# Query parts copied on the chip and a shorter context store, in a four-layer transformer kernel

## The chip, the cores and the metric

The kernel runs on one core of a Trainium2 chip. A core has TensorE (PE; its weight loads are shown apart as PEld), VectorE (DVE), ScalarE (ACT), GpSimd (POOL) and SyncE (SP), each with an instruction queue of its own that runs in order, and 16 DMA engines that all queues share. The metric is device time in microseconds, the median of several executions. One execution is also taken with the hardware profiler, and all views below are of that one.

## The reference

Four layers run one after the other on x of shape [8, 512, 256]; each adds to its input. The change lies in the first, an attention with 16 heads of 16 channels and relative positions:

```python
q = split_heads(hidden_states @ Wq + bq)          # k and v likewise
scores = einsum('bhqd,bhkd->bhqk', q, k) / scale
pos_k = (rel_embeddings @ Wk + bk)                # 128 positions
c2p = take_along_axis(einsum('bhqd,hpd->bhqp', q, pos_k), c2p_pos, -1)
p2c = swapaxes(take_along_axis(einsum('bhkd,hpd->bhkp', k, pos_k), p2c_pos, -1))
probs = softmax(scores + (c2p + p2c) / scale, axis=-1)
ctx = einsum('bhqk,bhkd->bhqd', probs, v)
out = layer_norm(ctx @ Wo + bo + hidden_states)   # with scale and bias
```

Behind it come a feed-forward layer, a second attention and a mixture of experts, which the change leaves as they are.

## The kernel before

A first stage (to about 150 us of the span) normalizes x, projects it to q, k and v, and splits each float of q and k into three bf16 parts that add up to it (parts 0, 1, 2, from the largest to the smallest). The parts lie in DRAM in `q_stack_d` and `k_stack_d`. A product of two floats is then six products of parts: a stack of 6 x 16 = 96 rows, six rows of parts of 16 channels each, is multiplied in one matmul. `Q_ORDER` and `K_ORDER` say which part stands in which of the six rows. Two of the six rows of `q6` hold parts that two other rows hold as well; before the change each of the six is loaded from DRAM. `k6` has six more rows, for keys far away.

The attention stage (about 150 to 1355 us) runs 128 units. A unit is one head, one half of the batches (four batches, j = 0 to 3) and one tile t of 128 queries; four units with one head and one half make a group, and use one of four slots of `q6` and `k6`. `each_step` writes the order out by hand: sixteen steps (w = 0 to 15) form the body of a loop, and step w works on several units at once. For each j, PE does the scores of unit w, the table of products with positions `table_a` of unit w + 3 (`A_LEAD`), the transposes of the probabilities of unit w - 1, `table_b` of unit w + 4 (`B_LEAD`), and at j = 1 the product with v of unit w - 2. ACT and DVE copy the tables out of PSUM into `a_stage` and `b_stage`. From there SP stores them in DRAM (`c2p_d`, `p2c_d`, L704 and L709) and reads them back with a skew (`read_skewed`, L671), which picks for every pair of query and key the column of its distance. The columns that are constant beyond a distance are not read but filled by POOL (L745) from end columns that it copied out of the stages (L771).

SP's order in a step is: p2c reads for unit w + 2 (four DMAs, after the POOL fill), c2p reads for unit w + 1 (four), one quarter of the loads of the next but one group (`load_quarter`: w % 4 = 0 loads key rows 0 to 2, 1 loads key rows 3 to 5 and the far rows, 2 and 3 load three query rows each; each row is 16 partitions of 4 KB), the position tables of the next head in every eighth step, the store of `a_stage`, the store of `b_stage`, and, in w % 4 = 1, the store of the context of the group that ended two steps before (L715). POOL's order is: in every eighth step the copy of v, the p2c fill, the c2p fill, then the copies of the end columns as the stages become ready.

PE waits for all 13 loads of a group (`GROUP_LOADS`) at the first `table_b` and `table_a` of the group. `table_b` reads keys alone and comes one step earlier than `table_a`, which reads queries. The first `table_a` of a group falls into a step with w % 4 = 1, its first `table_b` into one with w % 4 = 0.

The context: PE multiplies the probabilities by v and by a block of 16 ones, so that of 32 rows per batch 16 hold the context and 16 the sum of the row, 16 times the same. ACT copies the 128 rows to `ctx_raw`, and all 128 are stored. The next stage reads the sums back, inverts them and scales the context.

Of the kernel before, what the change touches and what calls it, by code (L numbers as in the profile page):

```python
# [14 lines left out]
P = 128  # L15
# [49 lines left out]
def build(nc, a, out, taps=None):  # L65
# [8 lines left out]
    with whole:  # L74
# [35 lines left out]
        ctx_d = dram("ctx_d", [H, B, 2 * D, S], F32)  # L110
# [94 lines left out]
        Q_ORDER, K_ORDER = (0, 1, 2, 0, 1, 0), (0, 0, 0, 1, 1, 2)  # L205
        def load_quarter(eng, r, h, half, slot, done):
# [3 lines left out]
            for row in range(r % 2 * STACK // 2, (r % 2 + 1) * STACK // 2):  # L210
                eng.dma_start(stack[row * D:(row + 1) * D, slot], stack_d[ds(h * D, D), order[row], tokens]).then_inc(done, 16)
# [9 lines left out]
        with ExitStack() as st:  # L221
# [42 lines left out]
            with nc.Block() as block:  # L264
                @block.sync
                def _(sp):
# [12 lines left out]
                    for b in range(B):  # L279
# [9 lines left out]
                        if b == B - 3:  # L289
# [5 lines left out]
                            for r in range(TPB):  # L295
                                load_quarter(sp, r, 0, 0, 0, first_loaded)
# [11 lines left out]
                    sp.wait_ge(first_loaded, 16 * (2 * STACK + 3))  # L308
# [286 lines left out]
        with ExitStack() as st:  # L595
# [10 lines left out]
            group_loaded = [sem(f"group_loaded{s}") for s in range(4)]  # L606
# [49 lines left out]
            GROUP_LOADS = 16 * (2 * STACK + 1)  # L656

            with nc.Block() as block:
                @block.sync
                def _(sp):  # L660
# [12 lines left out]
                    def step(i, w):  # L673
# [17 lines left out]
                        if is_unit(i, w) and is_unit(*ahead(i, w, 2 * TPB)):  # L691
                            slot = (w // TPB + 2) % 4
                            load_quarter(sp, w % TPB, 2 * i + w // 8 + 1, (w // TPB) % 2, slot, group_loaded[slot])
                        if isinstance(i, int) and i < 0:
                            load_quarter(sp, w % TPB, 0, 1, 1, group_loaded[1])
# [15 lines left out]
                        if is_unit(ic, wc) and wc % TPB == TPB - 1:  # L711
# [3 lines left out]
                            sp.dma_start(ctx_d[ds(2 * ic + g // 2, 1), (g % 2) * HB:(g % 2 + 1) * HB]  # L715
                                         .rearrange("h b m s -> (h b m) s"), ctx_raw[:, g % 2]
                                         ).then_inc(ctx_written[g % 2], 16)
                        if isinstance(i, int) and BODY * i + w == UNITS - 1:
                            sp.wait_ge(ctx_written[0], 16 * UNITS // TPB // 2)
                            for u in range(2):  # L720
                                for c in range(CC):
                                    heads = slice(c * H // CC, (c + 1) * H // CC)
                                    for dest, rows in ((ctx_in, slice(0, D)), (rsum_in, slice(D, 2 * D))):
                                        sp.dma_start(dest[:, u, c], ctx_d[heads, u:u + 1, rows, :]
                                                     .rearrange("h b d s -> h (b d) s")).then_inc(first_ctx_loaded[u], 16)
                    each_step(sp, step)
                    for g in range(2):
                        sp.wait_ge(ctx_written[g], 16 * UNITS // TPB // 2)
# [3 lines left out]
                def _(pool):  # L732
                    def copy_v(h, par):
                        pool.tensor_copy(v_h[:, par, :, 0:D], v_all[:, :, ds(h * D, D)]).then_inc(v_copied, 1)

# [1451 lines left out]
```

## Time and profile before

| | |
|---|---|
| median of the runs | 2640.88 us (3 runs, 2638.2 to 2650.49) |
| profiled execution | 2643.6 us |
| its span | 2641.9 us, 47029 instructions |
| PE, DVE, ACT, POOL busy | 73%, 62%, 38%, 34% of the span |
| mean granted clock of TensorE | 0.86 |
| DMA packets | 456.38 MB, 289895 packets |

The page gives one execution. A line of busy tenths cuts the span in 40 slices of 66 us, each digit the busy share of its slice in tenths. In the lists, "idle before" is the time an engine stood still just before instructions of a group, and what ended it. A timeline row has the start, the busy time, the engine, the line of the kernel, the operation, the tiles and the number of instructions merged into it. "SPq" is SP issuing DMAs: its time is that of the issue, not of the transfer.

### The profile page before, as it was taken

What the parts mean: (1) busy time and instruction counts of PE and PEld (TensorE: products, weight loads), DVE (VectorE), ACT (ScalarE), POOL (GpSimd) and SP (SyncE); (2) the same over time, 40 slices, a digit from 0 to 9 for tenths busy, and PEclk for the clock granted to TensorE, in tenths of its full rate; (3) what the DMA queues carried; (4) which work ended last, traced back from release to release, by engine and by line L of the source; (5) the groups of instructions that cost most, each with busy time, mean ns of one, the idle gap of its engine ahead of it and who ended that gap; (6) DMA issues with size and microseconds to landing.
All of it is one profiled execution on the core that took longest, in us unless ns stands there. A gap on an engine that the chain in (4) does not pass through costs nothing. (4 is left out here: it accounts for less than half of the span.)

```text
span 2641.9 us, 47029 instructions
## 1 busy us (share of the span) xinstructions
PE 1933.6 (73%) x13556; PEld 1436.1 (54%) x13557; DVE 1626.0 (62%) x3985; ACT 998.6 (38%) x2034; POOL 896.8 (34%) x1079
## 2 busy tenths in 40 slices
PE   6867777777777778777759999785624438999952
PEld 3436666566566656566646666543413416887631
DVE  8946666666666666566666555258774794444444
ACT  3435555555555555455523233233201103333100
POOL 4112222222222222223222222027753005555576
PEclk9978889898988898888879999886765558999986
DMA  4579999999989899899953120000000144456544
GB/s 149 186 246 273 282 274 290 271 283 271 290 268 287 258 291 280 266 276 282 280 166 99 34 79 0 0 0 0 1 0 27 40 191 136 154 154 147 121 130 124
DMA packets 289895, 456.38 MB, mean 173 GB/s; under 512 B 38464, under 2 KB 224880, under 8 KB 289680
## 3 DMA queue, kind: packets, MB, share of 16 engines
q1 hardware_dynamic: 273360, 411.34, 51.6%
q0 software_dynamic: 16320, 42.39, 6.6%
q8 instruction: 108, 1.77, 0.3%
q14 instruction: 107, 0.88, 0.1%
HBM read 236.65 MB, written 216.92 MB: 172 GB/s over the span
## 5 line engine op out<-in xcount | busy, mean ns | idle before, releaser
L935 DVE CUSTOM_DVE_ANT_0 probs<-bank,c2p 128x512 f32<-128x512 f32 x512 | 351.6, 687 | 421.1 <-PE bank L832 217.3
L893 ACT ACTIVATE probs<-probs,neg_max 128x512 f32<-128x512 f32 x512 | 371.3, 725 | 73.4 <-DVE neg_max L935 72.9
L908 ACT COPY a_stage<-bank 128x320 f32<-128x320 f32 (+1 forms) x512 | 211.8, 414 | 417.4 <-PE bank L801 406.7
L944 DVE COPY probsT<-bank 128x512 f32<-128x512 f32 x512 | 351.1, 686 | 12.0 <-PE bank L842 11.3
L842 PE MATMUL bank<-ident,probs 128*128 128x128 f32 x2048 | 335.1, 289 | 1.0 <-ACT probs L893 0.9
L813 PE MATMUL bank<-tab,k 96*128 96x320 bf16 (+1 forms) x512 | 164.9, 322 | 199.9 <-DVE b_stage L887 155.0
L842 PEld LDWEIGHTS bank<-ident,probs 128*128 128x128 f32 x2048 | 276.6, 152 | 12.8 <-issue 1.8
L771 POOL COPY end_c2p<-a_stage 128x4 f32<-128x4 f32 (+1 forms) x128 | 24.8, 194 | 746.4 <-ACT a_stage L908 592.5
L2125 POOL DMA_INDIRECT p_x_tile<-y_d,p_token x160 | 152.5, 953 | 281.9 <-POOLq L1826 162.1
L832 PE MATMUL bank<-ident,p2c 128*128 128x128 f32 x1280 | 247.3, 294 | 0.0
L827 PE MATMUL bank<-k,q 96*128 96x384 bf16 (+1 forms) x512 | 166.3, 325 | 90.2 <-DMA p2c<-p2c_d 62.9
L813 PEld LDWEIGHTS bank<-tab,k 96*128 96x128 bf16 x512 | 52.3, 102 | 262.4 <-DVE b_stage L887 212.5
L745 POOL COPY c2p<-end_c2p 128x1408 f32<-128x1408 f32 (+2 forms) x192 | 176.0, 937 | 9.3 <-DVE neg_max L935 9.3
L832 PEld LDWEIGHTS bank<-ident,p2c 128*128 128x128 f32 x1280 | 162.2, 155 | 25.3 <-issue 3.9
L1991 PE MATMUL bank<-p_w_all,p_xT 128*128 x640 | 169.7, 388 | 1.5 <-issue 1.4
L1328 POOL TENSOR_TENSOR p_pv<-p_v,p_score 128x1024 f32<-128x1024 f32 (+1 forms) x32 | 144.1, 4531 | 71.8 <-DVE p_attn L1494 48.2
L801 PE MATMUL bank<-tab,q 96*128 96x320 bf16 (+1 forms) x512 | 164.1, 321 | 0.0
L855 PE MATMUL bank<-probsT,v_h 128*32 128x128 f32 x4096 | 161.4, 306 | 0.9 <-DVE probsT L944 0.9
L2134 POOL DMA_INDIRECT p_w_all<-o_sorted_d,p_slot x128 | 123.7, 966 | 52.2 <-issue 35.6
L2068 DVE TENSOR_TENSOR p_h<-bank,p_e_silu 128x128 f32<-128x128 f32 x160 | 46.7, 292 | 149.8 <-ACT p_e_silu L2050 149.8
L829 PE MATMUL bank<-k,q 102*128 102x128 bf16 (+1 forms) x512 | 137.4, 268 | 0.0
L855 PEld LDWEIGHTS bank<-probsT,v_h 128*32 128x32 f32 x4096 | 119.9, 122 | 28.7 <-issue 12.9
(262 smaller groups left out, 3682.1 us busy)
## 6 DMA issues: line engine op xcount, KB each, us to landing
p2c_d<-b_stage SPq DMA_DIRECT2D x64, 640.0 KB, 4.8
c2p_d<-a_stage SPq DMA_DIRECT2D x64, 640.0 KB, 4.5
p2c_d<-b_stage SPq DMA_DIRECT2D x64, 576.0 KB, 5.3
c2p_d<-a_stage SPq DMA_DIRECT2D x64, 576.0 KB, 3.7
p2c<-p2c_d SPq DMA_DIRECT2D x256, 144.0 KB, 4.5
c2p<-c2p_d SPq DMA_DIRECT2D x256, 144.0 KB, 4.4
o_sorted_d<-p_o_pair SPq DMA_DIRECT2D x80, 256.0 KB, 2.2
k<-k_stack_d SPq DMA_DIRECT2D x192, 64.0 KB
```

Source lines behind the costliest of these rows:

```text
L745: return pool.tensor_copy(dest[:, :, c0:c1], ends_of[:, side, :].unsqueeze(2).broadcast_to([P, HB, c1 - c0]))
L801: pe.matmul(bank[A_BANK][:, 0:width(t)], q6[NEAR_K, g, j * S + t * P:j * S + (t + 1) * P], tab6[:, w // 8, 0, first_col(t):first_col(t) + ...
L813: pe.matmul(bank[B_BANK][:, 0:width(t)], k6[NEAR_K, g, j * S + t * P:j * S + (t + 1) * P], tab6[:, w // 8, 1, first_col(t):first_col(t) + ...
L827: pe.matmul(sc[:, near], q6[NEAR_K, g, own], k6[NEAR_K, g, j * S + lo * P:j * S + (hi + 1) * P], start=True, stop=False, skip_group_check= ...
L832: last = pe.matmul(sc[:, kt * P:(kt + 1) * P], p2c[:, kt, j, (t - kt + 1) * P:(t - kt + 2) * P], ident[:], start=False, stop=kt == hi, is_ ...
L842: last = pe.transpose(bank[T_BANKS[j % 2]][:, kt * P:(kt + 1) * P], probs[:, w % 2, j, kt * P:(kt + 1) * P], ident[:])
L855: last = pe.matmul(bank[CTX_BANK][MV * j:MV * (j + 1), t * P:(t + 1) * P], v_h[:, w // 8, ((g % 2) * HB + j) * TPB + kt, :], probsT[:, w % ...
L893: act.activation(probs[:, w % 2, j, :], probs[:, w % 2, j, :], ACT.Exp, bias=neg_max[:, w % 2, j:j + 1], scale=-1.0).then_inc(exp_done, 1)
L908: act.copy(staged(a_stage, wa % 2, wa % TPB)[:, j, :], bank[A_BANK][:, 0:width(wa % TPB)]).then_inc(a_copied, 1)
L935: dve.tensor_tensor_reduce(probs[:, w % 2, j, :], bank[S_BANKS[(HB * w + j) % 3]][:], c2p[:, w % 2, j, :], -SCALE, LOWEST, ALU.add, ALU.mi ...
L944: dve.tensor_copy(probsT[:, wp % 2, j], bank[T_BANKS[j % 2]][:].rearrange("p (k q) -> p k q", k=TPB)).then_inc(probsT_copied, 1)
L1991: last = pe.matmul(bank[GU_BANKS[w % 2]][:, 0:2 * INNER], xT[:, w % 2, c, :], weights(of_round[w], 2 * c * INNER, 2 * (c + 1) * INNER), st ...
```

## The change

The parts of the query stack are put in another order, so that rows 0 and 1 hold the same parts as rows 2 and 3. Rows 2 and 3 are no longer loaded; POOL copies the 32 partitions of rows 0 and 1 to them (`double_q`), once before the loop, and then at the end of each step with w % 4 = 0 for the next group. The key rows change order with them, and so do the position tables, which use the same two orders. The one count of loads per group is split into three, for the keys, for query rows 0 and 1 and for query rows 4 and 5: `table_b` waits for the keys, `table_a` for rows 4 and 5 and for the copy. Of the context, each batch's 16 rows are stored by a DMA of their own, and one row of sums for each batch by a fifth; `ctx_d` has 17 rows per head and batch in place of 32. Behind the last unit the first reads of sums take the one row sixteen times.

```diff
@@ buffers and loads
-        ctx_d = dram("ctx_d", [H, B, 2 * D, S], F32)
+        ctx_d = dram("ctx_d", [H, B, D + 1, S], F32)
...
-        Q_ORDER, K_ORDER = (0, 1, 2, 0, 1, 0), (0, 0, 0, 1, 1, 2)
-        def load_quarter(eng, r, h, half, slot, done):
+        Q_ORDER, K_ORDER = (0, 1, 0, 1, 2, 0), (0, 0, 1, 1, 0, 2)
+        TWICE = 2 * D
+        def load_quarter(eng, r, h, half, slot, k_done, q_top_done, q_rest_done):
...
-            for row in range(r % 2 * STACK // 2, (r % 2 + 1) * STACK // 2):
+            rows, done = (((0, 1, 2), k_done), ((3, 4, 5), k_done), ((0, 1), q_top_done), ((4, 5), q_rest_done))[r]
+            for row in rows:
                 eng.dma_start(stack[row * D:(row + 1) * D, slot], stack_d[ds(h * D, D), order[row], tokens]).then_inc(done, 16)
...
-            GROUP_LOADS = 16 * (2 * STACK + 1)
+            K_LOADS, Q_LOADS, CTX_WRITES = 16 * (STACK + 1), 32, 16 * (HB + 1)
@@ SP, store of the context
-                            sp.dma_start(ctx_d[ds(2 * ic + g // 2, 1), (g % 2) * HB:(g % 2 + 1) * HB]
-                                         .rearrange("h b m s -> (h b m) s"), ctx_raw[:, g % 2]
-                                         ).then_inc(ctx_written[g % 2], 16)
+                            own = ctx_d[ds(2 * ic + g // 2, 1), (g % 2) * HB:(g % 2 + 1) * HB].rearrange("h b m s -> (h b) m s")
+                            for j in range(HB):
+                                sp.dma_start(own[j, 0:D], ctx_raw[MV * j:MV * j + D, g % 2]).then_inc(ctx_written[g % 2], 16)
+                            sp.dma_start(own[:, D], ctx_raw[D:P:MV, g % 2]).then_inc(ctx_written[g % 2], 16)
...
-                                    for dest, rows in ((ctx_in, slice(0, D)), (rsum_in, slice(D, 2 * D))):
-                                        sp.dma_start(dest[:, u, c], ctx_d[heads, u:u + 1, rows, :]
-                                                     .rearrange("h b d s -> h (b d) s")).then_inc(first_ctx_loaded[u], 16)
+                                    sp.dma_start(ctx_in[:, u, c], ctx_d[heads, u:u + 1, 0:D, :].rearrange("h b d s -> h (b d) s")
+                                                 ).then_inc(first_ctx_loaded[u], 16)
+                                    sp.dma_start(rsum_in[:, u, c], ctx_d[heads, u:u + 1, D, :].broadcast_to([H // CC, D, S])
+                                                 ).then_inc(first_ctx_loaded[u], 16)
@@ POOL
+                    def double_q(slot):
+                        pool.tensor_copy(q6[TWICE:2 * TWICE, slot], q6[0:TWICE, slot]).then_inc(q_doubled, 1)
...
                             copy_ends(wb, b_stage, end_p2c, b_ends_copied)
+                        if w % TPB == 0 and is_unit(i, w) and is_unit(*ahead(i, w, TPB)):
+                            slot = (w // TPB + 1) % 4
+                            pool.wait_ge(q_top_loaded[slot], Q_LOADS * (i + 1))
+                            pool.wait_ge(b_ends_copied, BODY * ib + wb + 1)
+                            apart(pool)
+                            double_q(slot)
+                            pool.wait_ge(q_doubled, 4 * i + w // TPB + 2)
+                            apart(pool)
...
                     copy_v(0, 0)
+                    pool.wait_ge(v_copied, 1)
+                    double_q(0)
+                    pool.wait_ge(q_doubled, 1)
@@ PE, table_a and table_b
                         if j == 0 and t == 0:
-                            wait_count(pe, group_loaded[g], GROUP_LOADS * (i + (1 if g else 0)))
+                            wait_count(pe, q_rest_loaded[g], Q_LOADS * (i + (1 if g else 0)))
+                            pe.wait_ge(q_doubled, 4 * i + g + 1)
...
-                            wait_count(pe, group_loaded[g], GROUP_LOADS * (i + (1 if g else 0)))
+                            wait_count(pe, k_loaded[g], K_LOADS * (i + (1 if g else 0)))
```

## Rows read from the trace of the kernel before

**Rows 1.** The page: DMA share in 40 slices; packets and bytes.
```profile
DMA  4579999999989899899953120000000144456544
DMA packets 289895, 456.38 MB, mean 173 GB/s; under 512 B 38464, under 2 KB 224880, under 8 KB 289680
```

**Rows 2.** Windows: length; busy PE, PEld, DVE, ACT, POOL; clock; DMA; GB/s.
```profile
150.00:1355.00 1205.00, 913.77 (x9472) 727.85 (x9472) 752.16 (x1794) 642.38 (x1313) 323.01 (x665) 0.89 0.93 274
```

**Rows 3.** Waits, 150 to 1355 us: who for whom, us, times, longest.
```profile
DVE probs L935 <- DMA c2p<-c2p_d: 186.2, 82, 8.8
PE bank L827 <- DMA p2c<-p2c_d: 62.9, 37, 6.3
PE bank L813 <- DMA q<-q_stack_d: 26.7, 22, 2.6
PEld bank L813 <- DMA q<-q_stack_d: 10.5, 7, 2.9
```

**Rows 4.** DMA issues: count, KB each, median us to landing.
```profile
p2c_d<-b_stage SPq DMA_DIRECT2D x64, 640.0 KB, 4.8
p2c_d<-b_stage SPq DMA_DIRECT2D x64, 576.0 KB, 5.3
q<-q_stack_d SPq DMA_DIRECT2D x192, 64.0 KB
ctx_d<-ctx_raw SPq DMA_DIRECT2D x32, 256.0 KB, 4.6
```

**Rows 5.** Timeline of SP: a step with w % 4 = 1.
```profile
698.70 3.01 SPq L671 DMA_DIRECT2D p2c<-p2c_d  x4
701.82 1.78 SPq L671 DMA_DIRECT2D c2p<-c2p_d  x4
703.79 1.30 SPq L211 DMA_DIRECT2D k<-k_stack_d  x3
705.27 0.28 SPq L213 DMA_DIRECT2D k<-far_stack_d  x1
705.68 0.36 SPq L704 DMA_DIRECT2D c2p_d<-a_stage  x1
706.25 0.35 SPq L709 DMA_DIRECT2D p2c_d<-b_stage  x1
706.85 0.71 SPq L715 DMA_DIRECT2D ctx_d<-ctx_raw  x1
707.83 3.09 SPq L671 DMA_DIRECT2D p2c<-p2c_d  x4
```

**Rows 6.** Costs on POOL: two fills by shape, a bf16 memset.
```profile
L745 POOL COPY p2c<-end_p2c 128x384 f32<-128x384 f32 x192 | 93.3, 506 | 4.0 <-POOL end_p2c L771 3.1 <-issue 0.3
L745 POOL COPY c2p<-end_c2p 128x1408 f32<-128x1408 f32 x64 | 87.3, 1365 | 9.3 <-DVE neg_max L935 9.3
L327 POOL MEMSET q<- x1: 6919/6919/6919, 6.7 to 6.7; 6x8192 bf16 x1
```

**Rows 7.** Timeline of PE, POOL and DVE at the step of rows 5.
```profile
697.63 0.29 PE L801 MATMUL bank<-tab,q 96*128 96x288 bf16 x1
...
697.83 0.19 POOL L771 COPY end_p2c<-b_stage 128x4 f32<-128x4 f32 x1 [0.76 <-ACT b_stage L887]
...
697.99 0.50 POOL L745 COPY p2c<-end_p2c 128x384 f32<-128x384 f32 x1
...
699.18 0.69 DVE L935 CUSTOM_DVE_ANT_0 probs<-bank,c2p 128x512 f32<-128x512 f32 x1 [1.08 <-PE bank L832]
...
700.79 0.68 DVE L935 CUSTOM_DVE_ANT_0 probs<-bank,c2p 128x512 f32<-128x512 f32 x1
```

**Rows 8.** Timeline at the stage's end.
```profile
1354.16 0.36 SPq L715 DMA_DIRECT2D ctx_d<-ctx_raw  x1
1358.82 2.34 POOL L789 TENSOR_TENSOR p_ctx<-p_ctx,p_rsum 128x1024 f32<-128x1024 f32 x1 [19.48 <-DVE p_rsum L951]
```

More of the change, by code:

```diff
@@ L295, in _ @@
                             for r in range(TPB):
-                                load_quarter(sp, r, 0, 0, 0, first_loaded)
+                                load_quarter(sp, r, 0, 0, 0, first_loaded, first_loaded, first_loaded)
                         if u:
@@ L307, in _ @@
                     sp.wait_ge(far_stored, 16 * 2 * B)
-                    sp.wait_ge(first_loaded, 16 * (2 * STACK + 3))
+                    sp.wait_ge(first_loaded, 16 * (2 * STACK + 1))
                 @block.gpsimd
@@ L605, in build @@
             ctx_raw = sb(st, "ctx_raw", [P, 2, S])
-            group_loaded = [sem(f"group_loaded{s}") for s in range(4)]
+            k_loaded = [sem(f"k_loaded{s}") for s in range(4)]
+            q_top_loaded = [sem(f"q_top_loaded{s}") for s in range(4)]
+            q_rest_loaded = [sem(f"q_rest_loaded{s}") for s in range(4)]
+            q_doubled = sem("q_doubled")
             head_loaded = [sem("head_loaded0"), sem("head_loaded1")]
@@ L692, in step @@
                             slot = (w // TPB + 2) % 4
-                            load_quarter(sp, w % TPB, 2 * i + w // 8 + 1, (w // TPB) % 2, slot, group_loaded[slot])
+                            load_quarter(sp, w % TPB, 2 * i + w // 8 + 1, (w // TPB) % 2, slot, k_loaded[slot],
+                                         q_top_loaded[slot], q_rest_loaded[slot])
                         if isinstance(i, int) and i < 0:
-                            load_quarter(sp, w % TPB, 0, 1, 1, group_loaded[1])
+                            load_quarter(sp, w % TPB, 0, 1, 1, k_loaded[1], q_top_loaded[1], q_rest_loaded[1])
                         if w % 8 == 0 and is_unit(i, w) and is_unit(*ahead(i, w, 8)):
@@ L714, in step @@
                             apart(sp)
-                            sp.dma_start(ctx_d[ds(2 * ic + g // 2, 1), (g % 2) * HB:(g % 2 + 1) * HB]
-                                         .rearrange("h b m s -> (h b m) s"), ctx_raw[:, g % 2]
-                                         ).then_inc(ctx_written[g % 2], 16)
+                            own = ctx_d[ds(2 * ic + g // 2, 1), (g % 2) * HB:(g % 2 + 1) * HB].rearrange("h b m s -> (h b) m s")
+                            for j in range(HB):
+                                sp.dma_start(own[j, 0:D], ctx_raw[MV * j:MV * j + D, g % 2]).then_inc(ctx_written[g % 2], 16)
+                            sp.dma_start(own[:, D], ctx_raw[D:P:MV, g % 2]).then_inc(ctx_written[g % 2], 16)
                         if isinstance(i, int) and BODY * i + w == UNITS - 1:
-                            sp.wait_ge(ctx_written[0], 16 * UNITS // TPB // 2)
+                            sp.wait_ge(ctx_written[0], CTX_WRITES * UNITS // TPB // 2)
                             for u in range(2):
@@ L917, in step @@
                             act.wait_ge(pv_made, BODY * iv + wv + 1)
-                            wait_count(act, ctx_written[g % 2], 16 * (2 * iv + g // 2))
+                            wait_count(act, ctx_written[g % 2], CTX_WRITES * (2 * iv + g // 2))
                             act.copy(ctx_raw[:, g % 2], bank[CTX_BANK][:]).then_inc(ctx_copied, 1)
```

2 lines of the change are left out of this document (1 added, 1 removed).

## The prediction

> **What bounds the kernel now.** I read the page first: in the slices from about 130 to 1350 us the DMA line stands at 8 and 9, and nowhere else in the span for long [rows 1]. The change touches only what lies there, the first attention, and a few loads at its two ends. The windows view of 150 to 1355 us puts numbers on it: the 16 DMA engines are busy for 0.93 of the stretch at 274 GB/s, while PE is busy 914 of 1205 us and DVE 752 [rows 2]. So the transfers have the highest share, but 0.93 is not 1. The waits view says who fills the rest [rows 3]: DVE waits 186.2 us in 82 places for the c2p reads, PE 62.9 us in 37 for the p2c reads, PE and its weight loads 37.2 us in 29 for the query loads. The stage has 128 units, so at most 82 of them, 0.64, start when a c2p read lands; the other 0.36 start when the engines' own chain (scores, c2p addition, exponential, transposes) is ready. I take this 0.64 as the share of a DMA gain that reaches the end, and 0.36 as the share of a PE gain or loss that does. This is a choice: it treats the two limits as taking turns, which is what the nearness of 0.93 to 1 suggests.
>
> The third view is SP's own timeline of one step [rows 5]. SP looks as if it never rested, but its four p2c reads take 3.01 us where the four c2p reads behind them, of the same size class, take 1.78. They come right behind the two large table writes, so the extra 1.2 us is SP held up by a full queue, not work of its own. SP therefore has room as long as the queue is full.
>
> **The change, part by part.** A group is four units that share a head and a half; there are 32.
>
> *Query loads.* Rows 2 and 3 of the query stack are no longer loaded: two of six 64 KB loads per group [rows 4]. Inside the stage 31 groups are loaded, so 62 x 65,536 bytes = 4.06 MB. SP issues one in about 0.43 us (three in 1.30 us for the key loads [rows 5]), so it saves 0.9 us a group, in the steps w % 4 = 2 and 3.
>
> *Context store.* One 256 KB store [rows 4] becomes four of 32 KB and one of 8 KB: 120 KB less, 32 times, 3.93 MB. SP pays four more issues in step w % 4 = 1. The old store took 0.71 us in the step shown; five new ones take, by the key loads, 4 x 0.43 and 0.28 as for the load of six rows [rows 5], 2.0 us: +1.3 us, up to +1.7 if the old one is taken unblocked, at the 0.35 us of the table writes.
>
> *Bytes.* Together 8.0 MB. At 274 MB per ms and a share of 0.93, a megabyte takes 0.93 x 1000 / 274 = 3.39 us of all 16 engines [rows 2], so 27.1 us of engine time goes. At the share of 0.64: **-17.4 us**; both ends: 0 and -27.1.
>
> *The wait for query loads at the first table_b.* Today table_b of a group's first unit waits for all 13 loads of the group, though it reads only keys; the last three query loads are issued one step earlier. Now it waits for the keys, loaded two steps earlier still, and the query wait moves to table_a, one step later. The 37.2 us [rows 3] go; at 0.36 that is **-13.4 us**; both ends 0 and -37.2.
>
> *The copy on POOL.* 32 partitions x 2048 bf16. No copy of bf16 stands in the trace; float copies take 0.506 us for 384 elements and 1.365 for 1408 [rows 6], 0.84 ns an element and 0.18 us fixed, so 1.9 us for 2048. The bf16 memset of 8192 elements took 6.92 us [rows 6], the same 0.84 ns an element, so two bytes are not moved faster; I take 1.9, with 1.0 (twice the rate) as the other end.
>
> *Where the copy stands.* It is put at the end of POOL's step w % 4 = 0, behind the copy of the b_stage end columns, although its source landed two steps before. PE needs it for table_a of the next group's first unit, at j = 0 of the very next step. In the step shown [rows 7] that table_a (96x288, line 801) starts at 697.63, and the end-column copy ends at 698.02. With 0.1 us for the wait, the new copy runs from 698.1 to 700.0, so PE stands 2.4 us at this instruction. Behind it in PE's order are the transposes of the previous unit, table_b and the scores for j = 1. Transposes then end near 700.8, DVE copies them (0.69) and a b_stage row, and its second c2p addition starts near 701.8 instead of 700.79: 1.0 us late, since the first addition (699.18) had itself waited 1.08 us. A start without such a wait would be up to 2.4 us late. 31 groups x 1.0 = 31 us; at 0.36, **+11.2 us**; both ends 0 and 31 x 2.4 = 74.
>
> *The same copy in front of POOL's fills.* Behind it on POOL is the p2c fill (697.99 [rows 7]), for which SP waits before its p2c reads (698.70 [rows 5]). The fill ends 1.9 us later, and so do the reads start. I take nothing: the two writes, at least 1.1 MB [rows 4], fill the queue for about 4 us at 274 GB/s, and the 1.2 us that SP loses there today goes first. The same holds for the +1.3 us of the context store against the next step's p2c reads (3.09 us [rows 5], so 1.3 of hold-up). If the queue were empty, both would cost: (1.9 + 1.3 - 0.9) x 31 = 71 us. The POOL wait for the upper query loads costs nothing: they were issued two steps before.
>
> *Ends of the stage.* The initial copy delays the first table_a by at most 1.9 us, once. The last context store is issued at 1354.16 and the scaling on POOL runs from 1358.82 for 2.34 us beside its landing [rows 8], so 1.3 us more of issue stays under it. Two loads fewer before the stage: nothing. First reads of sums: the same bytes.
>
> **Sum.** -17.4 - 13.4 + 11.2 = -19.6 us. The profiled execution took 2643.6 us (span 2641.9 and 1.7 around it), so 2624.0; the median of the runs lies 2.7 below that execution: **2621 us**, -0.75%.
>
> **A rule that speaks against the store.** The store's source shrinks from 128 partitions to 16 in each of four transfers; the trace shows the 128-partition store landing 4.6 us after issue [rows 4], and no 16-partition store at all. The Trainium skill, page "SBUF — State Buffer", section "Door 1: The DMA port swizzle", says that the rate depends on how many of 16 memory ports the partitions reach; by its formula 16 neighbouring partitions reach four. No run here shows it yet. By that rule the halved bytes would pass a quarter of the doors, and the store would save nothing.
>
> **Rivals.**
> *The narrow store* (the mechanism beside which the page is named): half the bytes, but at half the rate or less, since each transfer leaves from 16 partitions. The store's 3.93 x 3.39 x 0.64 = 8.5 us are lost, and the sum is -11.1: 2630 us. For it: nothing in the rows. Against: other transfers share the engines and can fill the gaps.
> *Both gains in full:* the hold-up by the queue is the only limit, and the late table_a hides behind the c2p wait. -27.1 and, where the query wait leads straight into a late unit, about a third of 37.2 more, 12: 2643.6 - 39 - 2.7 = 2602 us. For it: 0.93. Against: PE's waits for p2c and q show that it is not always far ahead.
> *PE waits for the copy* (the other side): table_a stands on PE's path in each step w % 4 = 1, all units behind it move, and the saved bytes only lower the DMA share. Price 31 x 1.0 = 31 us as in the group shown: 2643.6 + 31 - 2.7 = 2672; up to 74 where no c2p wait precedes. It decides once the next unit's c2p read has landed before PE gets there, that is, when DVE's wait in front of the following unit is shorter than the delay of 1.0 us. For it: PE at 914 of 1205 us, and reads that are issued only one unit ahead. Against: 186.2 us of c2p waits in 82 units, 2.3 us each, more than 1.0.
> *No change:* the gains and the late table_a cancel, or the stage is held by the reads' latency and not by bytes: 2641.
>
> **Chances.** Forecast (2608 to 2637) 0.42; narrow store 0.10; both in full 0.14; PE waits 0.22; no change 0.12. A measurement of this kernel can tell about 0.5%, 13 us, from no change, so faster means under 2628: the forecast for about 0.75 of its chance, all of "both in full" and a quarter of the narrow store, 0.48. Slower means above 2654: most of "PE waits", 0.22. Within: 0.30. The range leaves out the far halves of the two outer cases, the longer at the slow end, as 74 and 71 us were the outer bounds there: 2592 to 2676.
>
> **What will show it.** Right: line 813's wait for query loads is gone; DMA bytes fall by 8 MB (456.38 MB in all [rows 1], to about 448); the share in the stage stays near 0.93; DVE's c2p wait falls; a wait of PE line 801 for the POOL copy appears, near 2 us in 31 places, but the steps w % 4 = 1 are less than 1 us longer. Wrong: if the DMA share falls below 0.90 while the stage does not get shorter, the limit was PE's order; if p2c reads start 2 us later in w % 4 = 1 and PE's p2c wait grows beyond 63 us, POOL's place is the cause; if the POOL copy takes far over 2 us, the sum is off in that term; if the stage shrinks by over 40 us, the query wait was worth its whole 37.

## The result, and the profile after

The changed kernel is slower. Its median is 2696.59 us against 2641.49 for the kernel before, each of 8 runs: a ratio of 1.0203, with a 95% interval of 1.0184 to 1.0223. That is 54 us more, where the prediction said 20 less; it lies outside the range, on the other side. Below, a difference in us is (ratio - 1) x 2646, the usual median of the kernel before in these runs.

The page after, its span, its DMA line and its bytes (for [rows 1]):

```profile
span 2690.4 us, 47422 instructions
...
DMA  4579998898889989898963220000000143446544
...
DMA packets 287591, 448.26 MB, mean 167 GB/s; under 512 B 39104, under 2 KB 225520, under 8 KB 287376
```

The windows view of the attention stage after, 150 to 1400 us (for [rows 2], the same columns: PE, PEld, DVE, ACT, POOL, clock, DMA share, GB/s):

```profile
150.00:1400.00 1250.00, 930.55 (x9472) 739.65 (x9472) 756.02 (x1797) 641.45 (x1313) 382.37 (x697) 0.88 0.88 259
```

The bytes went as forecast, 456.38 to 448.26 MB, and the stage still grew, by some 45 us (the table of steps below). The DMA engines' share fell from 0.93 to 0.88: they stand idle for longer in a longer stage, which speaks against a limit by bytes (`short_rows` below tests it). PE's busy time for the same 9472 matmuls rose from 914 to 931 us, at a mean granted clock of 0.88 of full speed in place of 0.89; `late_spare_copy` below bears on whether that is a cause of the loss.

The waits view after, 150 to 1400 us (for [rows 3]):

```profile
DVE probs L958 <- DMA c2p<-c2p_d: 217.6, 88, 8.4
...
PE bank L850 <- DMA p2c<-p2c_d: 40.1, 29, 5.7
PE bank L824 <- POOL q L745: 38.9, 23, 2.4
```

The wait for query loads (37.2 us) is gone. In its place PE waits 38.9 us in 23 places for the copy on POOL, ahead of `table_a` (L824). DVE waits 31 us longer for the c2p reads, and PE 23 us less for the p2c reads.

The page's row of the new copy (busy us, mean ns, idle before), and the list of DMA issues after (for [rows 4]):

```profile
L745 POOL COPY q<-q 32x2048 bf16<-32x2048 bf16 x32 | 60.2, 1881 | 5.1 <-POOL end_p2c L782 5.0
```

```profile
q<-q_stack_d SPq DMA_DIRECT2D x128, 64.0 KB, 3.3
...
ctx_d<-ctx_raw SPq DMA_DIRECT2D x128, 32.0 KB
...
ctx_d<-ctx_raw SPq DMA_DIRECT2D x32, 8.0 KB
```

The timeline of SP after, one step with w % 4 = 1 (for [rows 5]); it begins with the last store of the step before it and ends with the first reads of the step behind it:

```profile
677.49 0.35 SPq L715 DMA_DIRECT2D p2c_d<-b_stage  x1
680.40 1.75 SPq L676 DMA_DIRECT2D p2c<-p2c_d  x4
682.27 2.94 SPq L676 DMA_DIRECT2D c2p<-c2p_d  x4
685.34 1.69 SPq L213 DMA_DIRECT2D k<-k_stack_d  x3
687.22 0.28 SPq L215 DMA_DIRECT2D k<-far_stack_d  x1
687.62 0.40 SPq L710 DMA_DIRECT2D c2p_d<-a_stage  x1
688.22 0.35 SPq L715 DMA_DIRECT2D p2c_d<-b_stage  x1
688.83 2.93 SPq L723 DMA_DIRECT2D ctx_d<-ctx_raw  x4
691.94 0.59 SPq L724 DMA_DIRECT2D ctx_d<-ctx_raw  x1
692.80 1.76 SPq L676 DMA_DIRECT2D p2c<-p2c_d  x4
```

POOL at the same place, after (for [rows 7]): the end columns, the new copy, the p2c fill.

```profile
677.35 0.19 POOL L782 COPY end_p2c<-b_stage 128x4 f32<-128x4 f32 x1 [0.76 <-ACT b_stage L910]
677.70 1.88 POOL L745 COPY q<-q 32x2048 bf16<-32x2048 bf16 x1 [0.16 <-POOL end_p2c L782]
679.87 0.50 POOL L756 COPY p2c<-end_p2c 128x384 f32<-128x384 f32 x1 [0.28 <-POOL q L745]
```

Two things stand here. From the store of `b_stage` to the first p2c read 2.9 us pass (677.49 to 680.40): SP waits for POOL's fill, which starts 2.5 us behind the end columns in place of 0.16 [rows 7], with the copy between them. And the five context stores hold SP from 688.83 to 692.53, 3.7 us, where the one store of before held it for 0.71 [rows 5].

The mean distance between the first p2c reads of one step and of the next, from SP's rows of 30 groups, says where the stage became longer:

| us per step | w % 4 = 0 | 1 | 2 | 3 | sum of a group |
|---|---|---|---|---|---|
| before | 9.49 | 9.44 | 8.64 | 9.45 | 37.0 |
| after | 9.63 | 12.00 | 6.48 | 10.30 | 38.4 |
| context part alone | 8.82 | 12.65 | 6.97 | 9.95 | 38.4 |
| query part alone | 10.26 | 9.07 | 7.97 | 9.76 | 37.1 |
| query part, copy early | 8.84 | 9.79 | 8.37 | 9.02 | 36.0 |

The step with the stores grows by 2.6 us and the step behind it gives 2.2 back; the two others grow by 1.0 together. 1.4 us a group remain, 45 us over 32 groups.

### The profile page after: what moved, and what is told of

Its sections match the earlier page's. It is cut to its first block and busy times, and to the rows that moved or that the text cites. A ratio compares the mean times of both kernels' runs of the same rounds, so it can differ in the third digit from the quotient of the medians.

```text
span 2690.4 us, 47422 instructions
## 1 busy us (share of the span) xinstructions
PE 1954.7 (73%) x13556; PEld 1449.3 (54%) x13557; DVE 1630.0 (61%) x3985; ACT 997.6 (37%) x2034; POOL 955.1 (35%) x1111
## 2 busy tenths in 40 slices
DMA packets 287591, 448.26 MB, mean 167 GB/s; under 512 B 39104, under 2 KB 225520, under 8 KB 287376
## 5 line engine op out<-in xcount | busy, mean ns | idle before, releaser
L865 PE MATMUL bank<-ident,probs 128*128 128x128 f32 x2048 | 342.1, 294 | 2.0 <-ACT probs L916 1.7
L850 PE MATMUL bank<-k,q 96*128 96x384 bf16 (+1 forms) x512 | 166.3, 325 | 64.0 <-DMA p2c<-p2c_d 40.1
L824 PE MATMUL bank<-tab,q 96*128 96x320 bf16 (+1 forms) x512 | 166.0, 324 | 46.9 <-POOL q L745 38.9
L878 PE MATMUL bank<-probsT,v_h 128*32 128x128 f32 x4096 | 167.6, 315 | 0.9 <-DVE probsT L967 0.9
```

What stands on the lines that cost most here:

```text
L850: pe.matmul(sc[:, near], q6[NEAR_K, g, own], k6[NEAR_K, g, j * S + lo * P:j * S + (hi + 1) * P], start=True, stop=False, skip_group_check= ...
L865: last = pe.transpose(bank[T_BANKS[j % 2]][:, kt * P:(kt + 1) * P], probs[:, w % 2, j, kt * P:(kt + 1) * P], ident[:])
L878: last = pe.matmul(bank[CTX_BANK][MV * j:MV * (j + 1), t * P:(t + 1) * P], v_h[:, w // 8, ((g % 2) * HB + j) * TPB + kt, :], probsT[:, w % ...
```

## The experiments

**The two parts apart.** `q_only` is the change with the old store; `ctx_only` is the kernel before with the new store alone.

```diff
@@ q_only, against the change
-                            for j in range(HB):
-                                sp.dma_start(own[j, 0:D], ctx_raw[MV * j:MV * j + D, g % 2]).then_inc(ctx_written[g % 2], 16)
-                            sp.dma_start(own[:, D], ctx_raw[D:P:MV, g % 2]).then_inc(ctx_written[g % 2], 16)
+                            sp.dma_start(ctx_d[ds(2 * ic + g // 2, 1), (g % 2) * HB:(g % 2 + 1) * HB]
+                                         .rearrange("h b m s -> (h b m) s"), ctx_raw[:, g % 2]
+                                         ).then_inc(ctx_written[g % 2], 16)
...
@@ ctx_only, against the change
-        Q_ORDER, K_ORDER = (0, 1, 0, 1, 2, 0), (0, 0, 1, 1, 0, 2)
+        Q_ORDER, K_ORDER = (0, 1, 2, 0, 1, 0), (0, 0, 0, 1, 1, 2)
...
```

> The query part of the change alone: rows 2 and 3 copied by POOL where the change puts it, waits split, and the context stored as before, in one DMA. Theory 1 (the copy comes too late: table_a of step w % 4 = 1 waits for POOL, and the p2c fill behind the copy too): +35 to +60 us against the kernel before, as much as the whole change. Theory 2 (SP's five issues for the context hold back the next unit's p2c and c2p reads): -15 to +10. Both in halves: about +25.

> The context part alone: four stores of 16 rows and one of the sums in place of one store; the query rows all loaded as before. Theory 1 (late copy): -10 to +5 us. Theory 2 (SP's issues): +35 to +60, with SP's five issues taking near 3.9 us in steps w % 4 = 1 and DVE's waits for c2p growing. Both in halves: about +25.

Measured: `q_only` 0.9993 (0.9971 to 1.0015) and `ctx_only` 1.0192 (1.0164 to 1.0219), -2 and +51 us; together nearly the whole +54. So the query part as it stands gains nothing and the store brings the loss. SP's timeline in `ctx_only`:

```profile
689.49 0.35 SPq L710 DMA_DIRECT2D p2c_d<-b_stage  x1
690.10 2.90 SPq L718 DMA_DIRECT2D ctx_d<-ctx_raw  x4
693.18 0.58 SPq L719 DMA_DIRECT2D ctx_d<-ctx_raw  x1
694.03 1.76 SPq L672 DMA_DIRECT2D p2c<-p2c_d  x4
```

The hold-up of 1.2 us that the p2c reads had before (3.01 against 1.78, [rows 5]) did not take in the new issues. It moved to them: four stores take 2.90, and the reads behind them 1.76. Over 30 groups the five stores take 3.7 us on average where the one took 0.5, and the reads behind them 2.06 in place of 3.05, so 1.0 of the 3.1 us more comes back there.

**The copy moved.** `copy_early` is the whole change, with the copy behind the c2p fill of the same step in place of behind the end columns; `q_early` has that and the old store.

```diff
                             last.then_inc(c2p_filled, 1)
+                        if w % TPB == 0 and is_unit(i, w) and is_unit(*ahead(i, w, TPB)):
...
+                            double_q(slot)
                         ia, wa = ahead(i, w, A_LEAD)
...
                             copy_ends(wb, b_stage, end_p2c, b_ends_copied)
-                        if w % TPB == 0 and is_unit(i, w) and is_unit(*ahead(i, w, TPB)):
...
-                            double_q(slot)
```

> The whole change, but the copy stands between POOL's c2p fill and its copies of the end columns in the same step, where POOL idles 4 to 9 us; table_a should then wait for nothing and the fills start when they did. Theory 1: the loss goes, -20 to +5 us against the kernel before. Theory 2: the loss stays, +40 to +60. Both: about +25.

> The query part alone, with the copy at the early place: 4 MB less to load, no wait for queries at table_b, no late copy. Theories 1 and 2 both: faster than before, by the bytes and the wait that goes -10 to -30 us (2612 to 2630); if it is not, the saved loads were worth nothing on the path.

Measured: 1.0129 (1.0091 to 1.0168), +34 us, and 0.9873 (0.9850 to 0.9895), -34 us. The place of the copy is worth 20 us in the whole change (give or take 11, by the two intervals) and 32 in the query part. The new store costs 68 us between these two.

**What in the store costs.** `store_in_four` cuts the old store into four of 32 partitions, with the same bytes. `four_small_more` keeps the old store and adds four DMAs of 16 partitions and 1 KB each. `store_by_pool` gives the five new stores to POOL, behind its c2p fill of the next step. `store_spread` leaves them on SP, but behind the loads of the next two steps, two and three of them.

```diff
@@ store_in_four, against before
+                            for j in range(HB):
+                                sp.dma_start(own[j], ctx_raw[MV * j:MV * (j + 1), g % 2]).then_inc(ctx_written[g % 2], 16)
...
@@ four_small_more, against before
+                            for j in range(HB):
+                                sp.dma_start(own[j], ctx_raw[MV * j:MV * j + D, g % 2, 0:16]).then_inc(ctx_written[g % 2], 16)
...
@@ store_by_pool, against ctx_only, in POOL's step
                             last.then_inc(c2p_filled, 1)
+                        store_ctx(pool, *ahead(i, w, -3 if is_unit(i, w) else -2))
...
@@ store_spread, against copy_early, in SP's step behind load_quarter
+                            store_ctx(*ahead(i, w, -3), range(2))
+                            store_ctx(*ahead(i, w, -4), range(2, HB + 1))
...
```

> The kernel before, with its context store of 128 rows cut into four DMAs of 32 partitions: the same bytes, three more issues, none of the copy. The context part alone cost +49 us. If SP's issues cost (theory 2a), three more in place of four: +30 to +45. If it is the narrowness of 16 partitions that makes the transfers slow (theory 2b): under +20.

> The kernel before with its one store, and behind it four DMAs of 16 partitions x 64 bytes to a tensor of their own: four more issues, next to no bytes. Theory 2a (issues): +35 to +55, as the context part alone. Theory 2b (narrow transfers of many bytes): 0 to +15.

> The context part alone, but its five DMAs are issued from POOL, behind its c2p fill of step w % 4 = 2, where POOL waits 4 us and more for ACT. SP issues one DMA less than before. Theory 2a (SP's issue time ahead of the reads): the +49 us go, -15 to +10. Theory 2b (narrow transfers): most of the loss stays, +25 to +50.

> The whole change with the copy at the early place, and the five stores on SP moved behind the query loads of the next two steps (two in w % 4 = 2, three in 3), so behind the reads of their step and in place of the query loads that are gone. Same five issues. If their place ahead of the next unit's reads is what costs: from +34 (copy at the early place, stores as in the change) to about -25, near the query part with the early copy (-33). If the number of issues as such costs: +10 to +34.

Measured: `store_in_four` 1.0112 (1.0070 to 1.0154), +30 us for three more issues and no byte more. `four_small_more` 1.0209 (1.0166 to 1.0252), +55 us for four more issues of 1 KB, as much as the whole change. `store_by_pool` 0.9927 (0.9902 to 0.9952), -19 us: the same five narrow stores, on another queue, are faster than the kernel before. `store_spread` 1.0045 (1.0025 to 1.0065), +12 us, 46 above `q_early`: the other place on SP saves a third of the cost, not more.

SP in `four_small_more`, the small DMAs on L722:

```profile
695.58 0.34 SPq L717 DMA_DIRECT2D ctx_d<-ctx_raw  x1
696.10 2.89 SPq L722 DMA_DIRECT2D small_d<-ctx_raw  x4
699.25 1.75 SPq L673 DMA_DIRECT2D p2c<-p2c_d  x4
```

And the DMA issues of `store_by_pool`, with their landing times:

```profile
ctx_d<-ctx_raw POOLq DMA_DIRECT2D x128, 32.0 KB, 3.1
...
ctx_d<-ctx_raw POOLq DMA_DIRECT2D x32, 8.0 KB, 4.1
```

1 KB takes SP as long as 32 KB did (2.89 and 2.90 for four). So it is the issues on SP's queue that cost, not the bytes. That it is not the width either is what `store_by_pool` says: the stores are as narrow there, and the loss is gone. The price that the prediction worked out beside the Trainium skill, page "SBUF — State Buffer", section "Door 1: The DMA port swizzle", did not show. The rate of a narrow store no run here measures: 32 KB from 16 partitions landed in 3.1 us on POOL's queue, 256 KB from 128 in 4.6 on SP's [rows 4], so bytes and queue differ as well.

**Bytes alone, the wait alone.** `short_rows` is the kernel before with as many loads, of which two per group, from the fifth group on, carry 128 columns in place of 2048; the other columns keep what lay there. `waits_apart` is the kernel before with all its loads, but `table_b` waits for keys and `table_a` for queries.

```diff
@@ short_rows, against before
+                n = 128 if r > 1 and row in (2, 3) and not (isinstance(h, int) and h < 2) else (B // 2) * S
+                eng.dma_start(stack[row * D:(row + 1) * D, slot, 0:n], stack_d[ds(h * D, D), order[row], half * (B // 2) * S:half * (B // 2) * S + n]
+                              ).then_inc(done, 16)
@@ waits_apart, against before: table_a, then table_b
-                            wait_count(pe, group_loaded[g], GROUP_LOADS * (i + (1 if g else 0)))
+                            wait_count(pe, q_loaded[g], Q_LOADS * (i + (1 if g else 0)))
...
-                            wait_count(pe, group_loaded[g], GROUP_LOADS * (i + (1 if g else 0)))
+                            wait_count(pe, k_loaded[g], K_LOADS * (i + (1 if g else 0)))
...
```

> The kernel before, but from the fifth group on rows 2 and 3 of the query stack load 128 of 2048 columns each (the rest keeps older data, so those products use wrong parts): 3.4 MB less moved, as many issues. If SP's issues are the limit: -5 to +3 us. If bytes are, as the prediction had it: 3.4 x 3.39 x 0.64 = -7.5, up to -11.7.

> The kernel before with all its loads, but table_b waits for the key loads alone and table_a for the query loads. The prediction's term: -13 us (0 to -37). If SP's issues are the limit: -8 to +3, since PE's wait at table_b only took the place of one for a read.

Measured: `short_rows` 0.9992 (0.9973 to 1.0011), -2 us, between -7 and +3. Its page and its window:

```profile
DMA packets 289895, 452.94 MB, mean 171 GB/s; under 512 B 39360, under 2 KB 225776, under 8 KB 289680
```

```profile
150.00:1355.00 1205.00, 913.22 (x9399) 728.29 (x9400) 749.11 (x1793) 641.65 (x1312) 322.00 (x665) 0.89 0.92 271
```

3.4 MB less changed only the DMA share, from 0.93 to 0.92. `waits_apart`: 0.9962 (0.9948 to 0.9976), -10 us. Since `q_early` has that wait apart as well, the rest of it (two loads fewer, the copy, the new order) is worth the other 24 us.

**Which way the late copy costs.** `late_spare_copy` is `q_early` with a second copy, of about 2.2 us, at the late place. Nothing reads it, and PE does not wait for it.

```diff
                             copy_ends(wb, b_stage, end_p2c, b_ends_copied)
...
+                            for part in range(2):
+                                pool.tensor_copy(spare[TWICE:2 * TWICE], q6[0:TWICE, slot, 2 * S * part:2 * S * (part + 1)]).then_inc(spare_copied, 1)
...
```

> The query part with the early copy, and at the late place a second copy of the same columns to a spare tile that nobody reads (two halves, about 2.2 us): PE waits for nothing, but the p2c fill and SP's p2c reads behind it start later. Query part with early copy: -33; with late copy: -1. If PE's wait at table_a is what the late copy costs: -25 to -33. If it is the late fill and reads: -5 to +5.

Measured: 0.9989 (0.9972 to 1.0006), -3 us: of the 34 us of `q_early` 31 are lost, as much as in `q_only`, though PE has no wait for the copy. SP's wait for POOL's p2c fill in the kernels before, `q_early`, `q_only`, `late_spare_copy` and after, in this order (waits of SP in the stage: us, times, longest):

```profile
SPq L671 <- POOL p2c L745: 26.8, 47, 1.7
```

```profile
SPq L676 <- POOL p2c L754: 31.5, 56, 1.7
```

```profile
SPq L676 <- POOL p2c L754: 82.8, 63, 2.7
```

```profile
SPq L677 <- POOL p2c L755: 93.9, 65, 4.1
```

```profile
SPq L676 <- POOL p2c L756: 70.9, 55, 3.8
```

The wait follows the place of a copy, whoever reads it. An early copy leaves it near where it was; a late one adds 51 and 62 us to it, and the kernel loses 31 to 32. DVE's wait for the c2p reads, which SP issues behind the p2c reads, grows with it; in `q_early`, `q_only` and `late_spare_copy`:

```profile
DVE probs L956 <- DMA c2p<-c2p_d: 144.8, 71, 4.8
...
DVE probs L956 <- DMA c2p<-c2p_d: 171.5, 84, 8.2
...
DVE probs L965 <- DMA c2p<-c2p_d: 192.5, 91, 8.4
```

The window of `late_spare_copy` bears on PE's speed:

```profile
150.00:1355.00 1205.00, 901.90 (x9472) 720.38 (x9472) 752.62 (x1796) 644.83 (x1313) 446.22 (x759) 0.91 0.91 271
```

PE is busy for 12 us less than in the kernel before, at a granted clock of 0.91 in place of 0.89 [rows 2], and the kernel takes as long. So the 17 us that PE was busy for longer in the changed kernel do not by themselves explain its loss.

**SP's time without DMAs.** To part the time that SP takes from what an issue does to the queue, 26 semaphore increments were put into SP's order of the kernel before: in `pause_ahead` behind the context store, ahead of the next reads (1.90 us, 32 times: 61 us in all), in `pause_behind` behind the query loads of steps w % 4 = 2, ahead of the store of `a_stage` (1.53 us, 31 times: 47 us). `store_behind` moves the old store, one issue, to that second place, behind the loads of the next step, and `early_and_behind` does so in `q_early`.

```diff
@@ pause_ahead, against before, behind the context store
+                            for k in range(26):
+                                apart(sp)
@@ pause_behind, against before, behind load_quarter
+                        if w % TPB == 2 and is_unit(i, w) and is_unit(*ahead(i, w, -3)):
+                            for k in range(26):
+                                apart(sp)
@@ store_behind, early_and_behind, behind load_quarter
+                        if is_unit(i, w):
+                            store_ctx(*ahead(i, w, -3))
...
```

> The kernel before, and behind its context store 26 more semaphore increments on SP (about 1.7 us by the 0.06 us between two of SP's small instructions), once a group, ahead of the next step's reads. No DMA more. If SP's time ahead of the reads is what the stores cost: 1.7 x 31 = +45 to +55 us, as four more issues (+54). If it is the DMAs as such (queue, descriptors): 0 to +15.

> The same 26 increments behind the query loads of the step w % 4 = 2, so behind that step's reads and ahead of its stores. If only the moment of the reads counts: 0 to +15 us. If SP is short of time wherever it is spent, as the spread stores suggest: +30 to +55.

> The kernel before with its one context store moved from the end of the step w % 4 = 1 to behind the query loads of the next step. It took SP 0.8 us ahead of the reads with its gaps. If the moment of the reads counts: -10 to -26. If SP is short of time anywhere: -5 to +5.

> The query part with the early copy (-33) and that one store, of all 128 rows, behind the query loads of the next step. If the moment of the reads counts: -40 to -58; else about -33. It is to be set beside the whole change with stores by POOL (-41).

Measured: `pause_ahead` 1.0070 (1.0045 to 1.0096), +19 us, 0.3 of the pause and outside both ranges expected. `pause_behind` 1.0166 (1.0136 to 1.0196), +44 us, 0.93 of it. `store_behind` 1.0000 (0.9977 to 1.0023), and `early_and_behind` 0.9883 (0.9839 to 0.9927), -31 us, not to be told from `q_early`. SP in two groups of `pause_ahead`, then in `pause_behind`:

```profile
684.46 0.64 SPq L715 DMA_DIRECT2D ctx_d<-ctx_raw  x1
687.29 2.05 SPq L671 DMA_DIRECT2D p2c<-p2c_d  x4
...
723.46 0.34 SPq L715 DMA_DIRECT2D ctx_d<-ctx_raw  x1
726.07 3.06 SPq L671 DMA_DIRECT2D p2c<-p2c_d  x4
```

```profile
697.84 1.56 SPq L211 DMA_DIRECT2D q<-q_stack_d  x3
701.10 0.36 SPq L707 DMA_DIRECT2D c2p_d<-a_stage  x1
```

In both groups of `pause_ahead` the reads start some 2 us after the store's issue has ended. In the second they still take 3.06, but the first is the usual case: of 30 groups 22 take less than 2.3, where in the kernel before none does. So a pause uses most of the hold-up up, and that is why it costs so little at this place.

The same can be read for the other runs. The table counts from the end of the store of `b_stage` ahead of the reads, means over 30 groups; the reads are those behind the context store, and in the last two rows those behind the late copy.

| us | reads start later by | the four p2c reads take | c2p reads behind them end later by | loss per group |
|---|---|---|---|---|
| `pause_ahead`, against before | 2.1 | 2.13 (before: 3.05) | 0.9 | 0.6 |
| `store_in_four`, against before | 2.4 | 2.06 | 1.2 | 0.9 |
| `ctx_only`, against before | 3.1 | 2.06 | 1.8 | 1.6 |
| `four_small_more`, against before | 3.4 | 2.02 | 2.0 | 1.7 |
| `q_only`, against `q_early` | 1.8 | 2.02 (`q_early`: 2.73) | 1.3 | 1.0 |
| `late_spare_copy`, against `q_early` | 2.1 | 2.09 | 1.4 | 1.0 |

Every delay of the reads is worked off in part, by 0.6 to 1.0 us at the p2c reads and, behind the context store, by some 0.3 more at the c2p reads, whether SP pauses, waits for POOL or issues. Of what is left at the end of the c2p reads, 0.6 to 0.9 is lost. So the pause cost less than four small DMAs (19 us against 55) mainly because it delayed the c2p reads half as much; a cost of the DMAs beyond SP's time need not be assumed, and within the intervals (0.2 us a group for the pause) it is not ruled out.

**More off SP's queue.** `early_and_pool` is the whole change with the early copy and the stores issued by POOL. `query_loads_by_pool` is `waits_apart` with the six query loads issued by POOL behind its c2p fill, and `all_by_pool` is `early_and_pool` with its four.

```diff
@@ early_and_pool, against copy_early, in POOL's step
                             last.then_inc(c2p_filled, 1)
+                        store_ctx(pool, *ahead(i, w, -3 if is_unit(i, w) else -2))
@@ query_loads_by_pool (all_by_pool alike): SP loads only with w % TPB < 2; in POOL's step
+                        if w % TPB > 1 and is_unit(i, w) and is_unit(*ahead(i, w, 2 * TPB)):
+                            slot = (w // TPB + 2) % 4
+                            load_quarter(pool, w % TPB, 2 * i + w // 8 + 1, (w // TPB) % 2, slot, k_loaded[slot], q_loaded[slot])
```

> The whole change with both causes taken away: the copy at the early place, the five stores issued by POOL. Query part with early copy -33, stores by POOL -17: if they add, -50, about 2598 us; if POOL's issues get in the way of the early copy and the fills, -25 to -40.

> The kernel before with the waits for keys and queries apart (-10 us alone), and its six query loads of a group issued by POOL behind its c2p fill instead of by SP: the same bytes, six issues fewer on SP, no copy. If SP's issue time is the limit, at the 0.37 to 0.42 us that an issue has cost in the other runs: -10 and up to -78 more, less where another limit comes first; at least -40. If what counts is only the moment at which the reads follow the stage's stores (loads stand behind the reads in a step, so that moment moves less): -10 to -20.

> The whole change with the early copy and the stores by POOL (-41), and its four query loads of a group issued by POOL too: four more issues off SP. If SP's issue time is still the limit: up to -52 more, about -60 to -90; if the engines' own order (PE, ACT, DVE) or POOL, which then issues nine DMAs a group, is: -30 to -50.

Measured: `early_and_pool` 0.9845 (0.9820 to 0.9871), a median of 2604.59 us, -41 us: the fastest of all, though its interval overlaps that of `q_early` (-34). `query_loads_by_pool` 1.0011 (0.9986 to 1.0035), outside both ranges expected and 13 us worse than `waits_apart`, and `all_by_pool` 0.9883 (0.9840 to 0.9926), -31 us, not surely worse than `early_and_pool`. The window of `early_and_pool` to the end of its own, shorter stage, with POOL busy for 460 us in place of 323 [rows 2], and the DMA share at 0.94, with 8 MB less to move:

```profile
150.00:1315.00 1165.00, 891.83 (x9472) 715.20 (x9472) 750.92 (x1794) 642.70 (x1313) 459.59 (x857) 0.91 0.94 277
```

In `query_loads_by_pool`, POOL's loads, SP's c2p reads of the same step, and SP's longest wait in the stage:

```profile
642.60 1.43 POOL L212 DMA_DIRECT2D q<-q_stack_d  x3
```

```profile
643.83 1.78 SPq L673 DMA_DIRECT2D c2p<-c2p_d  x4
```

```profile
SPq L707 <- ACT a_stage L916: 124.7, 66, 9.0
```

SP now waits 124.7 us for `a_stage`. In the kernel before that row, which [rows 3] does not hold, read as follows:

```profile
SPq L704 <- ACT a_stage L908: 43.6, 52, 5.1
```

In `waits_apart` it is 43.2 us as well. The 81 us more are as much as six issues a group took SP, 0.43 us each (an estimate, 83 us by [rows 5]). So SP's time saved turned into a wait for the engines' chain. POOL also issues the loads just ahead of SP's c2p reads, where SP issued them behind. Which of the two ate the gain is open: a run with the loads on POOL but later was not made.

## Why the prediction was wrong

*The context store on SP: priced at nothing, measured 51 us alone, 56 and 68 beside the query part.* This is the step that failed. It put the five issues at 2.0 us, 1.3 more than the old store, by the key loads, and let the 1.2 us by which the p2c reads are held up go first. That room exists: the reads gave back 1.0 us in `ctx_only` and 0.9 in `pause_ahead`. But the issues took 3.7 us, 3.1 more than the old store, since the first four now stand where the reads stood and are held up themselves. So the p2c reads end 2.1 us later in each group, and the c2p reads behind them 1.8, where the prediction had 0.1. DVE's wait for the c2p reads shows it (186.2 to 217.6 us).

*The copy in front of POOL's p2c fill: priced at nothing by the same argument, measured 20 to 32 us.* SP stands still for it, as its waits show. The prediction had the chain right (copy, fill, p2c reads, all 1.9 us late) and dismissed it. It said that the sign of this cost would be PE's p2c wait beyond 63 us; that wait fell to 40.1. The delay shows instead at what SP issues behind those reads, the c2p reads, which end 1.3 us later of the 1.8 by which the p2c reads start later; the hold-up did absorb the rest. The prediction's other end, with the queue empty, was 71 us for both delays less 0.9 us of issue. The measured 32, 56 and -24 add up to 64, near it in part by luck: the stores' delay was larger than the 1.3 us in that sum, and each delay was lost only in part.

*The copy and `table_a`: priced at +11.2, not to be told from nothing.* PE's wait is real (38.9 us in 23 places). But in `late_spare_copy`, which is without it, the loss is the same; a few us may still be PE's, since the spare copy holds SP up for 62 us and the other for 51. The rival "PE waits for the copy" gave 2672, the nearest of the rivals' numbers, for a reason that the runs do not bear out. The sign that the prediction set for a limit by PE's order, a DMA share below 0.90 in a stage that does not get shorter, came true (0.88) and pointed the wrong way: the wait that grew was DVE's for the c2p reads.

*The bytes: priced at -17.4.* `short_rows` took 3.44 MB away, for which the same price gives -7.5 us; it measured -2, with -7 as its better end. Scaled to 8.0 MB that is between -17 and +7, so the price stands at its very edge at best. Reading 0.93 as nearness to a limit by bytes was not borne out: the share went with the speed, to 0.88 in the longer stage and 0.94 in the shorter one of `early_and_pool`.

*The query wait: priced at -13.4, measured -10* (-14 to -6). Here the mechanism and the size were right; of the 37.2 us of wait 0.27 reached the end (0.17 to 0.37), beside the 0.36 taken for PE's share.

*Two issues fewer per group: 0.9 us of SP, counted in no term.* `q_early` less `waits_apart` is -24 us, 0.7 us a group. The bytes are worth at most 8 of it by `short_rows`, so most of the rest should be the issues; that is inferred, since no run drops the issues and keeps the bytes.

*What was right besides:* the copy (1.881 us against 1.9), the bytes, and that the store's width would not matter much. The account in steps, from one run to the next, is -10 and -24 for the query part, +32 for the place of its copy and +56 for the store; it gives the +54 by construction, and in another order the steps differ (20 for the place of the copy, 51 or 68 for the store).

Why SP's time counts is argued, not shown. SP issues a unit's reads one unit ahead, behind the stores of the step before, and these wait for tables that PE makes only after its earlier units. So SP and the engines form a ring, in which a delay on SP comes back at the next step. `pause_behind` fits that, at 0.93 in a place where the next issue, the store of `a_stage`, is not held up (0.36 us). What doesn't follow is the gain the other way: six issues off SP in `query_loads_by_pool` brought nothing, and one issue at another place in `store_behind` nothing either. More time on SP costs nearly in full at one place, and at the other what the hold-up leaves of it; less time pays only until another wait, as that for `a_stage`, takes over.

## What to carry to other kernels

Before you cut a transfer into narrower ones to save bytes, count the issues on the queue that also issues the reads the engines wait for: four DMAs of 1 KB per group cost more here than 3.4 MB saved. When an operation is put into an engine's order, price it by whoever waits for what stands behind it, not only by its own reader; moving it past one fill and giving the stores' issues to an engine with room turned +54 us into -41. When you read a repeated step, read all its repeats: one group of `pause_ahead` alone would have told the opposite of the other 22. A busy share of 0.93 tells that transfers are in flight nearly always, not that bytes are the limit: only a run with fewer bytes and equally many issues can tell that.

## What the runs showed of the hardware

Issues that follow each other on SP's queue take it about 0.44 us each, for key loads of 64 KB (three in 1.30, [rows 5]) as for table reads (four in 1.76, above). Four issues behind the two table stores and the context store's place take longer, whatever they move: 3.05 us on average for the reads in the kernel before, 2.8 for 32 KB stores (`ctx_only`), 3.2 for 1 KB ones (`four_small_more`), with single groups between 1.7 and 4.4. The hold-up thus belongs to the place behind those stores, and smaller transfers do not make it smaller. A pause of some 2 us there takes 0.9 us of it away on average, though not in every group. In `after` a hold-up even stood at the c2p reads (2.94), the second four behind a pause of 2.6 us. What holds SP up there no run shows; that it is a full queue is the prediction's reading.

On POOL's queue three loads of 64 KB took 1.43 us to issue, and the kernel with five narrow stores there is 19 us faster than with one of 128 partitions on SP. The Trainium skill, page "DMA: Bandwidth & Descriptors", section "Issuing engines are not separate DMA queues", says that issuing from several engines saves only the time of the issue, which is usually small beside the transfer. The trace agrees: an issue of the five stores takes SP 0.7 us on average (3.7 for five), and landing takes 3.1 to 4.1 (`store_by_pool`). Small beside the transfer is not small in effect, though: the 3.7 us a group are worth 70 us here, the distance from `ctx_only` to `store_by_pool`.
